# Both attentions with two FP32R parts on 32-row tiles, stacked on chip, each projection in the attention's own block

## The chip, the cores and the metric

The program runs on the 8 cores of one Trainium2 chip, all doing the same kind of work at once: cores 0 to 3 are one die, cores 4 to 7 the other. A core has TensorE (PE, its weight loads shown as PEld), VectorE (DVE), ScalarE (ACT), GpSimd (POOL) and SyncE (SP, here only the issuer of most DMAs). Each pair of cores shares a sequence of 1024 tokens. The metric is the device time of one execution in microseconds, that of the slowest core.

## The reference

Activations are 128 wide. Four stages follow each other, each a residual on a layer norm:

```python
x = x + _L0_attn_ref(_layernorm(x), ...)   # 16 heads of 8, RMS norm of q and k, 1024 keys, not causal
x = x + _L0_ffn_ref(_layernorm(x), ...)    # six layers of windowed attention and gated MLP
x = x + _L1_attn_ref(_layernorm(x), ...)   # latent of 64, 16 query heads of 8, ONE shared key/value head, causal
x = x + _L1_ffn_ref(_layernorm(x), ...)    # FP4-quantised gated MLP
```

The change touches the first and the third. The first computes `softmax(q k^T) v` for 16 heads on 1024 queries and 1024 keys and multiplies by `Wo`; the third does the same with one shared key and value head, `scale = 8 ** -0.5` and a causal mask, on the 512 queries (four tiles of 128) that a core owns.

## The kernel before

**The stages.** `full_attention` calls `project_heads` and `attend` (tag att0); then comes `local_transformer` (six layers, most of the time, untouched but for its layer norm); `multi_query_attention` calls `project_latent` and `attend` (tag att1); `fp4_mlp` ends the work. Each of these is one or more blocks: at a block's end all engines meet at a barrier. The page shows tiles of both attentions as `att_...`.

**Three BF16 parts in DRAM.** A query or key is split into three BF16 parts (high, middle, low; L234 to L245 and L266 to L271), which `project_heads` stores to DRAM (`q_parts`, `k_parts`, L154, L155) along with the values (`v_rows`, L151). `attend` reads them back in `load(g)` (L379 to L402) for each group `g` of four heads: three copies of each query part against the three key parts, 9 products of 8 rows, 72 rows, and three more rows that hold the negated row maximum in three parts (against rows of ones). So a score matmul contracts 75 rows: `QS` is `[75, QBLK, NGRP, 4, 512]`, `KS` `[75, KG, KH, 1024]`, both BF16. `project_latent` (L770 to L839) does the same for att1 with one key head.

**Steps and units.** A step `n` is a block of 512 queries and a group of four heads: 8 steps in att0, 4 in att1. A step has 8 units, one for each tile `i` of 128 keys. In a unit TensorE makes the scores of heads 0 and 1 into the two banks of `pS[0]`, those of heads 2 and 3 into `pS[1]` (L531), ScalarE takes the exponentials of two heads at once (L563, 128x1024), and `mix(i - 1)` multiplies the previous unit's exponentials by the values, four heads on four tiles of 32 columns (L520, F32). After the step `pZ` holds the sums and, in a row of ones, the denominators; ScalarE copies it (L565), and `invert` and `normalise` send the denominators through two small DMAs (L416, L418), a reciprocal (L611), a spread matmul into `pX` (L469) and a product (L616).

**The search for the maximum.** Before a step can start, its row maxima must be known. TensorE computes the scores once more with the queries as weights (L452, 32 matmuls of 512 keys a step in att0, 24 of mixed width in att1), into two banks `pM`, and VectorE reduces each (L633). Then `neg_max` (L637) is transposed (`turn`, L462), copied (L643), cut into three parts by POOL (L581 to L587) and placed into `QS` by three DMAs (`place_shift`, L410).

**The order by hand.** A list `aside` gives each unit of the search and each turn, normalisation and projection a slot; `beside` takes what is due between the score matmuls, after each head or pair of heads. The search runs `START` slots ahead of step 0:

```python
START, PER_STEP = NM + LATER + 12, NM + 1     # NM = 32 in att0, 24 in att1; LATER = 2
pe.wait_ge(max_read, max(at - 1, 0))          # maximum_scores: two banks
```

In att1 a mask is added by a BF16 matmul of 128 rows after each score (L534) and after each search matmul that reaches the diagonal (L455).

**SP's order.** SP issues `load(0)`, the weights, `load(1)`, `place_shift(0)`, `load(2)`, `load(3)`, and only then, for each step, `invert(n - 1)` and `place_shift(n + 1)` (L420 to L437). In att0 VectorE, ScalarE and POOL also carry a guest, the FP4 quantisation of the last stage's weights (L675 to L722); its loads are issued by POOL at the start of att0's block.

**Layer norms.** `layer_norm_all` (its lines L868 to L923), called ahead of the local layers, of att1 and of the MLP, spreads the row factors `rs` by a VectorE-made diagonal (L891) and one 512-column matmul with a tile of ones (L877); `project_heads` has its own copy of this (L210, L174).

Of the kernel before, what the change touches and what calls it, by code (L numbers as in the profile page):

```python
# [12 lines left out]
F32 = mybir.dt.float32  # L13
BF16 = mybir.dt.bfloat16
# [15 lines left out]
PARTS = 3  # L30
STACK = PARTS * PARTS * HD
# [50 lines left out]
def project_heads(nc, tag, d, XR, ident, ones, ones_mean, w, q_parts, k_parts, v_rows):  # L82

    with ExitStack() as ctx:
        sb, ps, sem, sem2 = alloc(ctx, nc, tag)  # L90
        cen = sb("cen", [P, 2, CH])
        sq = sb("sq", [P, 2, CH])
        ve = sb("ve", [P, 2, CH // P])
        rs = sb("rs", [P, 2, CH // P])
        rs_diag = sb("rs_diag", [P, 2, CH])
        xn = sb("xn", [P, 2, CH])
        mhalf = sb("mhalf", [P, 1])
        qk = sb("qk", [P, 2, 2, CH])
        qkn = sb("qkn", [P, 2, 2, CH])
        rest = sb("rest", [P, 2, 2, CH])  # L100
        hml = sb("hml", [P, 2, PARTS, 2, CH], BF16)
        vn = sb("vn", [P, 2, CH // P, P])
        sqqk = sb("sqqk", [P, 2, 2, CH])
        NMS = 2 * CH // P * HEADS
        ms = sb("ms", [P, 2, NMS])
        rms_sb = sb("rms_sb", [P, 2, NMS])
        rinv = sb("rinv", [P, 2, NMS])
        rinv_wide = sb("rinv_wide", [P, 2, 2, CH // P, P])
        w_sb = sb("w_sb", [P, 3 * P])
        bias = sb("bias", [P, 2])  # L110
        vbias = sb("vbias", [P, P])
        head_mean = sb("head_mean", [P, HEADS])
        gain = sb("gain", [P, 2])
        pA = [ps(f"pA{u}", [P, CH]) for u in range(2)]
        pQ = [ps(f"pQ{u}", [P, CH]) for u in range(2)]
        pK = [ps(f"pK{u}", [P, CH]) for u in range(2)]
        pV = [ps(f"pV{u}", [P, CH]) for u in range(2)]
        x_loaded, consts_loaded = sem2("x_loaded"), sem("consts_l")
        w_loaded, mhalf_set = sem("w_loaded"), sem("mhalf_set")
        mean_ready, cen_ready, sq_ready, var_ready = (sem2(n) for n in ("mean_r", "cen_r", "sq_r", "var_r"))  # L120
# [6 lines left out]

        def cols(u):
            return slice(u * CH, (u + 1) * CH)

        def square_cols(u):
            return sqqk[:, u].rearrange("p s n -> p (s n)")

# [151 lines left out]

# [1920 lines left out]
```

## Time and profile before

| | us |
|---|---|
| median of 3 runs | 1584.11 (1577.12 to 1584.51) |
| profiled execution, its own time | 1587.61 |
| its span, slowest core (core 5) | 1585.8 |
| spans of the other seven cores | 1563.1 to 1574.5 |
| PE, DVE, ACT, POOL busy on core 5 | 1313.5, 1224.5, 920.9, 868.9 |

The span runs from the first to the last instruction of a core; the execution's own time is 1.8 us longer. Busy time of an engine says little where stages differ, so the stages are read one by one: the granted TensorE clock (PEclk, 1.00 is 2.4 GHz and 0.50 is 1.2 GHz) and each engine's busy time in each stretch. A line of the timeline gives start, duration, engine, line of the kernel, operation and tiles, how many instructions are merged in it, and in brackets how long the engine had been idle and who ended that. F32 matmuls of 512 columns stand as two records each.

### The profile page before, as it was taken

Reading aid. Unit: us, or ns where it says so; the run is one execution under the profiler, and the core shown is the slowest. Engines: PE = TensorE matmul, PEld = TensorE weight load, DVE = VectorE, ACT = ScalarE, POOL = GpSimd, SP = SyncE. Lnnn points to the kernel's source line nnn. Section 1 sums busy time; section 2 is a strip of 40 time slices with the busy share of each in tenths; the row PEclk is TensorE's granted clock in tenths of the full one; section 3 lists DMA queues with packets and bytes.
Section 4 is the critical chain, followed back from the end, with each engine's and each line's share of the span. In section 5 each row is a group of like instructions: output and inputs, shape, how many; then the busy total and the mean of one; then the engine's idle time right before and its main releaser. Section 6 shows DMA issues by size and latency. Waiting matters only on the chain. (4 is left out here: it accounts for less than half of the span.)

```text
span 1585.8 us, 32268 instructions; the slowest of 8 cores (1563.1 to 1585.8 us)
## 1 busy us (share of the span) xinstructions
PE 1313.5 (83%) x12093; PEld 832.4 (52%) x12093; DVE 1224.5 (77%) x1958; ACT 920.9 (58%) x1583; POOL 868.9 (55%) x479
## 2 busy tenths in 40 slices
PE   6187999985689999999999999989999997649954
PEld 4011222212567777777777777777777775303422
DVE  3385776706899999999999999999999994256435
ACT  3014554553567777777777777777777773104622
POOL 0122243005878788878887888788877770000001
PEclk8557888897799999999999999999999998557975
DMA  1321000005234333443344345344543331010000
GB/s 39 101 63 38 2 1 2 2 2 155 52 97 119 98 95 94 115 91 94 94 118 88 94 95 118 88 94 98 123 86 85 87 89 37 2 47 17 3 1 7
DMA packets 250667, 108.38 MB, mean 68 GB/s; under 512 B 230015, under 2 KB 235727, under 8 KB 250098
## 3 DMA queue, kind: packets, MB, share of 16 engines
q1 hardware_dynamic: 250322, 105.73, 27.8%
q8 instruction: 98, 1.61, 0.4%
q0 software_dynamic: 192, 0.59, 0.1%
q14 instruction: 55, 0.45, 0.1%
HBM read 77.55 MB, written 28.13 MB: 67 GB/s over the span
## 5 line engine op out<-in xcount | busy, mean ns | idle before, releaser
L1509 POOL TENSOR_TENSOR lt_rn<-lt_ssg,lt_mhalf 128x16 f32<-128x16 f32 x96 | 301.8, 3144 | 26.4 <-DVE lt_ssg L1609 21.1
L633 DVE TENSOR_REDUCE att_row_max<-att_pM 128x1 f32<-128x512 f32 x352 | 220.7, 663 | 103.9 <-PE att_pM L452 85.1
L1517 POOL TENSOR_TENSOR lw_rot_c<-lw_qn,lt_tab_g 128x1024 f32<-128x1024 f32 x96 | 229.1, 2386 | 84.6 <-DVE lw_qn L1616 71.2
L563 ACT ACTIVATE att_PT<-att_pS 128x1024 f32<-128x1024 f32 (+3 forms) x192 | 168.0, 916 | 131.4 <-PE att_pS L531 102.0
L452 PE MATMUL att_pM<-att_KS,att_QS 75*128 75x512 bf16 x352 | 161.0, 465 | 80.9 <-DMA att_KS<-att_ones_row 37.1
L1616 DVE TENSOR_TENSOR lw_qn<-lt_raw,lt_rn 128x1024 f32<-128x1024 f32 x96 | 159.6, 1663 | 19.0 <-POOL lt_rn L1509 18.6
L1627 DVE TENSOR_TENSOR lt_rot_s<-lw_qn,lt_tab_g 128x512 f32<-128x512 f32 x192 | 170.8, 930 | 0.8
L581 POOL CAST att_shift_parts<-att_shift 16x128 bf16<-16x128 f32 x12 | 3.4, 280 | 286.4 <-DVE att_shift L643 286.4
L452 PEld LDWEIGHTS att_pM<-att_KS,att_QS 75*128 75x128 bf16 x352 | 36.5, 105 | 230.6 <-DVE att_row_max L633 117.7
L1187 PE MATMUL lt_pP<-lw_w_hi,lt_x_hi 128*128 128x512 f32 x288 | 140.4, 488 | 9.5 <-DVE lw_w_lo L1574 4.8
L1365 ACT ACTIVATE lt_raw<-lt_pP 128x512 f32<-128x512 f32 x192 | 114.2, 595 | 49.4 <-PE lt_pP L1189 46.7
L1533 POOL TENSOR_TENSOR lt_rot_s<-lt_rot_s,lw_rot_c 128x1024 f32<-128x1024 f32 x48 | 142.1, 2960 | 0.0
L531 PE MATMUL att_pS<-att_QS,att_KS 75*128 75x512 bf16 (+3 forms) x384 | 132.1, 398 | 3.3 <-ACT att_PT L563 3.1
L1246 PE MATMUL lt_pZ<-lw_v_blk,lt_ex_t 128*32 128x128 f32 x3072 | 105.3, 278 | 33.1 <-DVE lt_z_n L1664 31.7
L1601 DVE TENSOR_REDUCE lt_ss<-lt_sq 128x8 f32<-128x512 f32 x192 | 125.7, 674 | 0.6 <-ACT lt_sq L1367 0.5
L1367 ACT ACTIVATE lt_sq<-lt_pP 128x512 f32<-128x512 f32 x192 | 115.4, 601 | 4.5 <-DVE lt_ss L1601 4.5
L1246 PEld LDWEIGHTS lt_pZ<-lw_v_blk,lt_ex_t 128*32 128x32 f32 x3072 | 80.3, 110 | 67.8 <-issue 67.8
L1417 ACT ACTIVATE lw_k_t<-lt_pT 64x512 f32<-64x512 f32 x192 | 113.6, 592 | 3.9 <-PE lt_pT L1194 1.6
L1189 PE MATMUL lt_pP<-lw_w_hi,lt_x_lo 128*128 128x512 f32 x288 | 115.5, 401 | 0.0
L1188 PE MATMUL lt_pP<-lw_w_lo,lt_x_hi 128*128 128x512 f32 x288 | 115.2, 400 | 0.0
L1194 PE MATMUL lt_pT<-ident,lt_rot_s 128*128 128x128 f32 x768 | 101.7, 276 | 6.5 <-DVE lt_rot_s L1637 5.4
L520 PE MATMUL att_pZ<-att_PT,att_VS 128*32 128x512 f32 (+3 forms) x768 | 103.9, 617 | 2.1 <-ACT att_PT L563 2.1
(281 smaller groups left out, 2734.1 us busy)
## 6 DMA issues: line engine op xcount, KB each, us to landing
lw_v_blk<-lt_v SPq DMA_DIRECT2D x384, 128.0 KB, 3.9
lt_v<-lt_v_sb SPq DMA_DIRECT2D x48, 512.0 KB, 4.5
lw_stage<-l_wqkv SPq DMA_DIRECT2D x30, 256.0 KB
att_QS<-q_parts SPq DMA_DIRECT2D x36, 96.0 KB
lw_w_o<-l_wo SPq DMA_DIRECT2D x6, 512.0 KB, 6.1
att_KS<-k_parts SPq DMA_DIRECT2D x12, 192.0 KB
lw_w<-l_w SPq DMA_DIRECT2D x6, 341.0 KB, 4.9
lw_w<-l_w SPq DMA_DIRECT2D x6, 192.0 KB, 5.5
```

The costliest lines, as they stand in the source:

```text
L452: mm = pe.matmul(pM[at % 2][:, 0:width], QS[:, qb, g, j, qt * P:(qt + 1) * P], KS[:, kg, min(j, KH - 1), kh * CH:kh * CH + width], start=T ...
L531: mm = pe.matmul(pS[h][:, k, c0:CH], KS[:, kg, min(j, KH - 1), i * P:(i + 1) * P], QS[:, qb, g, j, c0:CH], start=True, stop=not causal)
L563: act.activation(PT[:, (2 * i + h) % 4, :, c0:CH], pS[h][:, :, c0:CH], ACT.Exp).then_inc(exps, 1)
L633: dve.tensor_reduce(row_max[:, j * QSLOT + qt, kh:kh + 1], pM[at % 2][:, 0:width], AX.X, ALU.max).then_inc(max_read, 1)
L1187: pe.matmul(pP[c % 2][:, :], x_hi[n % 2][:, :], w_hi[b][:, cols], start=True, stop=False)
L1246: mm = pe.matmul(pZ[w * WIN:(w + 1) * WIN, h * P:(h + 1) * P], ex_t[:, 4 * f + h, w * WIN:(w + 1) * WIN], v_blk[:, w, 4 * f + h], start=Tr ...
L1509: pool.tensor_tensor(rn[:, side], ssg[:, side], mhalf[:, :].to_broadcast([P, LH]), ALU.pow).then_inc(rn_ready, 1)
L1517: pool.tensor_tensor(rot_c[:, side], qn[:, side], bcast_mid(tab_g[:, 0, side, :], LH), ALU.mult).then_inc(rot_c_ready, 1)
L1533: pool.tensor_tensor(rot_s[:, 0], rot_s[:, 0], rot_c[:, 0], ALU.add).then_inc(rot_q_ready, 1)
L1601: dve.tensor_reduce(ss[:, side, 8 * half:8 * half + 8], sq[:, half].rearrange("p (h n) -> p h n", n=LD), AX.X, ALU.add).then_inc(ss_done, 1)
L1616: dve.tensor_tensor(qn[:, side], raw[:, side], bcast_last(rn[:, side], LD), ALU.mult).then_inc(qn_ready, 1)
L1627: mm = dve.tensor_tensor(rot_s[:, side, :, 32 * h:32 * h + 32], qn[:, side, :, 32 - 32 * h:64 - 32 * h], bcast_mid(tb, LH), ALU.mult)
```

## The change

The three BF16 parts become two FP32R parts, `high` and `low`, and nothing goes through DRAM. The four heads of a group lie on four tiles of 32 rows: three products (high by high, high by low, low by high) of 8 rows make 24 rows, two more hold the shift in two parts, the rest is zero. `QS` is `[128, QBLK, NGRP, 512]` and `KS` `[128, KG, 1024]`, both FP32R. They are built by TensorE: `stack(i)` multiplies a part by a 0/1 selection matrix (`select`, 32 rows by 128 columns, loaded from DRAM and copied to FP32R by VectorE) into a bank of `pS`, and ScalarE copies it, for keys with a bias that writes the ones. Att0 has 16 stacks, att1 has 6; three are needed for step 0's search, and the rest stand between its slots. The projections become sources of instructions inside `attend`'s block, using its PSUM banks; the values are written straight into `VS`. A third bank `pM` takes the place of `pX`, and normalisation and projection take slots in the same ring. The order inside a unit, the lead of the search and the order of the search's heads (2, 3, 0, 1) change. The diagonals of the layer norms go: four 128-column matmuls with `rs` broadcast as weights spread the factors. Score masks of att1 come after both heads of a pair.

```diff
@@ sizes, slots and tiles in attend @@
-    for j in range(GRP):
-        for qt in range(QSLOT):
-            keys = 2 * (qt + 1) * P if causal else SEQ
-            for kh in range(-(-keys // CH)):
+    for qt in range(QSLOT):
+        keys = 2 * (qt + 1) * P if causal else SEQ
+        for kh in range(-(-keys // CH)):
+            for j in (2, 3, 0, 1):
                 max_units.append((j, qt, kh, min(CH, keys - kh * CH), causal and (kh + 1) * CH >= keys))
+    SLOT_BANKS = 3
+    stacks = []
+    for qb in range(QBLK):
+        for g in range(NGRP):
+            if g < KG and qb == 0:
+                stacks += [(1, u, g) for u in range(KHALVES)]
+            stacks.append((0, qb, g))
...
-    START, PER_STEP = NM + LATER + 12, NM + 1
+    START, PER_STEP = NM + LATER + 10, NM + 1
...
-        QS = sb("QS", [STACK + PARTS, QBLK, NGRP, GRP, CH], BF16)
-        KS = sb("KS", [STACK + PARTS, KG, KH, SEQ], BF16)
-        VS = sb("VS", [P, KG, QT, KH, 32])
+        QS = sb("QS", [P, QBLK, NGRP, CH], F32R)
+        KS = sb("KS", [P, KG, SEQ], F32R)
+        VS = sb("VS", [P, QT, KG * KH, 32])
...
@@ SP: load(g) goes @@
-                for a in range(PARTS):
-                    sp.dma_start(QS[STACK + a:STACK + a + 1, qb, g].rearrange("o j (t q) -> o (j t) q", q=P),
-                                 shift_parts[:, a, :]).then_inc(shift_placed[n % 2], 16)
+                for a in range(2):
+                    sp.dma_start(QS[3 * HD + a:P:32, qb, g].bitcast(F32).rearrange("j (t q) -> j t q", q=P),
+                                 shift_parts[:, a, :].bitcast(F32)).then_inc(shift_placed[n % 2], 16)
...
-            load(0)
+            src["sync"](sp)
+            sp.dma_start(select_f[:, :, :], w["select"]).then_inc(select_loaded, 16)
+            sp.dma_start(ones_rows[:, :], d["c_ones_rows"]).then_inc(select_loaded, 16)
             sp.dma_start(wo[:, :, :], w["wo_pad"]).then_inc(w_loaded, 16)
             sp.dma_start(spread_den[:, :], w["spread_den"]).then_inc(w_loaded, 16)
...
-            load(1)
             place_shift(0)
-            load(2)
-            load(3)
             for n in range(NS_):
...
@@ TensorE @@
+            def stack(i):
+                side, u, g = stacks[i]
+                high, low, ready, count = src["parts"](side, u)
+                rows = slice(0, HD) if side and causal else slice(32 * g, 32 * g + 32)
+                bank = pS[i // 2 % 2][:, i % 2]
+                pe.wait_ge(ready, count)
+                pe.wait_ge(stack_read, max(i - 3, 0))
+                pe.matmul(bank, select[rows, 2 * side], high[rows], start=True, stop=False)
+                pe.matmul(bank, select[rows, 2 * side + 1], low[rows], start=False, stop=True).then_inc(stacked, 1)
...
-                pe.wait_ge(max_read, max(at - 1, 0))
-                mm = pe.matmul(pM[at % 2][:, 0:width], QS[:, qb, g, j, qt * P:(qt + 1) * P],
-                               KS[:, kg, min(j, KH - 1), kh * CH:kh * CH + width], start=True, stop=not diagonal)
+                pe.wait_ge(slot_read, max(at - SLOT_BANKS + 1, 0))
+                mm = pe.matmul(bank[:, 0:width], QS[rows_of(j), qb, g, qt * P:(qt + 1) * P],
+                               KS[rows_of(j), kg, kh * CH:kh * CH + width], start=True, stop=not diagonal)
...
-                    beside(SLOTS * i + 1)
                     for h in range(2):
                         pe.wait_ge(exps, max(2 * (n * NU + i) + h - 1, 0))
                         for k in range(2):
                             j = 2 * h + k
-                            mm = pe.matmul(pS[h][:, k, c0:CH], KS[:, kg, min(j, KH - 1), i * P:(i + 1) * P],
-                                           QS[:, qb, g, j, c0:CH], start=True, stop=not causal)
-                            if causal:
+                            mm = pe.matmul(pS[h][:, k, c0:CH], KS[rows_of(j), kg, i * P:(i + 1) * P],
+                                           QS[rows_of(j), qb, g, c0:CH], start=True, stop=not causal)
+                        if causal:
+                            for k in range(2):
                                 mm = pe.matmul(pS[h][:, k, c0:c0 + P], ident_b[:, :], mask[:, 0, i % 2 * P:(i % 2 + 1) * P],
                                                start=False, stop=True)
-                            if k == 1:
-                                mm.then_inc(scores, 1)
-                            if k == 0 or h == 1:
-                                beside(SLOTS * i + 2 + h + k)
+                        mm.then_inc(scores, 1)
+                        beside(SLOTS * i + 2 + 2 * h)
...
+            src["tensor"](pe)
+            pe.wait_ge(select_ready, 1)
+            for i in range(stacks_for[0]):
+                stack(i)
             if causal:
                 pe.wait_ge(masks_set, 2)
+            for i in range(stacks_for[0], len(stacks)):
+                run_aside(2 * (i - stacks_for[0] + 1))
+                stack(i)
             run_aside(START)
...
@@ ScalarE @@
+            src["scalar"](act)
+            act.wait_ge(select_loaded, 32)
+            for i, (side, u, g) in enumerate(stacks):
+                dst = KS[:, g, u * CH:(u + 1) * CH] if side else QS[:, u, g]
+                act.wait_ge(stacked, i + 1)
+                if side:
+                    act.activation(dst, pS[i // 2 % 2][:, i % 2], ACT.Identity, bias=ones_rows[:, :]).then_inc(stack_read, 1)
+                else:
+                    act.activation(dst, pS[i // 2 % 2][:, i % 2], ACT.Copy).then_inc(stack_read, 1)
...
@@ GpSimd: two parts of the shift @@
-                pool.tensor_tensor(shift_rest[:, :], shift[:, :], shift_parts[:, 0], ALU.subtract).then_inc(shift_r, 1)
-                pool.wait_ge(shift_r, n + 1)
-                pool.tensor_copy(shift_parts[:, 1], shift_rest[:, :]).then_inc(shift_mid, 1)
-                pool.wait_ge(shift_mid, n + 1)
-                pool.tensor_tensor(shift_parts[:, 2], shift_rest[:, :], shift_parts[:, 1], ALU.subtract).then_inc(shift_done, 1)
+                pool.tensor_tensor(shift_parts[:, 1], shift[:, :], shift_parts[:, 0], ALU.subtract).then_inc(shift_done, 1)
...
@@ VectorE, the order in attend @@
                 dve.wait_ge(w_loaded, 48)
                 dve.tensor_copy(mask[:, :, :], mask_f[:, :, :]).then_inc(masks_set, 1)
                 dve.tensor_copy(ident_b[:, :], ident[:, :]).then_inc(masks_set, 1)
+            src["vector"](dve)
             if guest:
                 guest_work["vector"](dve)
...
@@ the parts, in head_projection (was project_heads) @@
+            for s, src in ((1, pK[u]), (0, pQ[u])):
+                dve.scalar_tensor_tensor(out=qkn[:, u, s], in0=qk[:, u, s], scalar=gain[:, s:s + 1],
+                                         in1=src, op0=ALU.mult, op1=ALU.mult).then_inc(qkn_ready[u], 1)
+            for k, s in enumerate((1, 0)):
+                dve.wait_ge(hi_ready[u], k + 1)
+                dve.tensor_tensor(low[:, u, s], qkn[:, u, s], high[:, u, s], ALU.subtract).then_inc(lo_ready[u], 1)
...
@@ layer_norm_all @@
-                pe.wait_ge(diag_ready[u], 1)
-                pe.matmul(pA[u][:, :], ones[:, :], rs_diag[:, u], start=True, stop=True).then_inc(rs_spread[u], 1)
+                pe.wait_ge(rs_ready[u], 1)
+                for t in range(CH // P):
+                    mm = pe.matmul(pA[u][:, t * P:(t + 1) * P], rs[:, u, t:t + 1].to_broadcast([P, P]), ident[:, :],
+                                   start=True, stop=True)
+                mm.then_inc(rs_spread[u], 1)
```

In att1 `latent_projection` runs TensorE's latent of all tokens first, then that of the core's own queries, then keys, queries and values, with the parts made as above.

## Rows read from the trace of the kernel before

**Rows 1.** Spans and mean granted clock of two of the eight cores.
```profile
core 1: 1564.2 us, clock 0.899
...
core 5: 1585.8 us, clock 0.887
```

**Rows 2.** Busy time by stage, core 5: stretch, its us, engines' busy us (instructions), PEclk, DMA share, GB/s.
```profile
42.00:72.20 30.20, 0.00 (x0) 0.00 (x0) 4.73 (x7) 2.21 (x2) 6.15 (x6) 0.50 0.36 106
72.20:105.10 32.90, 27.67 (x48) 4.79 (x48) 29.58 (x48) 0.00 (x0) 7.46 (x10) 0.50 0.26 59
105.10:350.30 245.20, 227.68 (x1009) 56.26 (x1010) 145.25 (x240) 131.60 (x137) 55.96 (x71) 0.83 0.05 12
...
1372.60:1408.00 35.40, 9.86 (x28) 3.63 (x28) 7.89 (x13) 6.79 (x11) 0.88 (x3) 0.60 0.19 47
1408.00:1435.90 27.90, 24.21 (x66) 5.45 (x67) 21.73 (x39) 0.00 (x0) 1.39 (x4) 0.50 0.05 16
1435.90:1515.20 79.30, 75.72 (x620) 34.55 (x619) 38.49 (x71) 46.08 (x69) 4.18 (x12) 0.93 0.03 8
```

**Rows 3.** Timeline of core 1, 215 to 224 us: one unit of att0, clock 1.00.
```profile
216.20 0.39 PE L452 MATMUL att_pM<-att_KS,att_QS 75*128 75x512 bf16 x1
...
216.52 1.07 PE L520 MATMUL att_pZ<-att_PT,att_VS 128*32 128x512 f32 x8
...
217.52 0.39 PE L452 MATMUL att_pM<-att_KS,att_QS 75*128 75x512 bf16 x1
...
217.95 2.48 DVE L633 TENSOR_REDUCE att_row_max<-att_pM 128x1 f32<-128x512 f32 x4 [0.56 <-PE att_pM L452]
...
218.66 1.94 ACT L563 ACTIVATE att_PT<-att_pS 128x1024 f32<-128x1024 f32 x2 [0.98 <-PE att_pS L531]
...
219.62 1.06 PE L520 MATMUL att_pZ<-att_PT,att_VS 128*32 128x512 f32 x8
```

**Rows 4.** Timeline of core 5, 128 to 172 us: PE in a unit of att0 at clock 0.50.
```profile
152.62 1.94 PE L520 MATMUL att_pZ<-att_PT,att_VS 128*32 128x512 f32 x8
...
158.01 1.94 PE L520 MATMUL att_pZ<-att_PT,att_VS 128*32 128x512 f32 x8
```

**Rows 5.** Timeline of core 1, ACT: the copies of pZ that end att0's last three steps.
```profile
280.89 0.60 ACT L565 ACTIVATE att_z_sb<-att_pZ 128x512 f32<-128x512 f32 x1 [1.19 <-PE att_pZ L520]
305.49 0.60 ACT L565 ACTIVATE att_z_sb<-att_pZ 128x512 f32<-128x512 f32 x1 [1.19 <-PE att_pZ L520]
324.73 0.60 ACT L565 ACTIVATE att_z_sb<-att_pZ 128x512 f32<-128x512 f32 x1 [1.19 <-PE att_pZ L520]
```

**Rows 6.** Timeline of core 5, 128 to 172 us: SP's late shift of step 1 and TensorE behind it.
```profile
141.18 2.66 SPq L410 DMA_DIRECT2D att_QS<-att_shift_parts  x3
...
145.03 1.03 PE L452 MATMUL att_pM<-att_KS,att_QS 75*128 75x512 bf16 x2 [10.76 <-DMA att_QS<-att_shift_parts]
```

**Rows 7.** Timeline of core 5, 0 to 108 us: query norm, weight quantiser's end, the first 32 reductions.
```profile
35.81 0.74 DVE L234 SCALAR_TENSOR_TENSOR proj_qkn<-proj_qk,proj_gain,proj_pK 128x512 f32<-128x512 f32 x1
...
58.54 1.36 DVE L682 TENSOR_TENSOR att_fw_xn<-att_fw_raw,att_fw_inv 128x1152 f32<-128x1152 f32 x1
...
72.94 22.19 DVE L633 TENSOR_REDUCE att_row_max<-att_pM 128x1 f32<-128x512 f32 x32 [13.04 <-PE att_pM L452]
```

**Rows 8.** Timeline of core 5, PE, 500 to 505 us: two FP32R products of a local layer.
```profile
502.00 0.40 PE L1188 MATMUL lt_pP<-lw_w_lo,lt_x_hi 128*128 128x512 f32 x1
502.24 0.40 PE L1189 MATMUL lt_pP<-lw_w_hi,lt_x_lo 128*128 128x512 f32 x1
```

**Rows 9.** Timeline of core 5, 340 to 400 us: the diagonals of the layer norm ahead of the local layers.
```profile
364.45 5.38 DVE L891 TENSOR_SCALAR lt_ln_rs_diag<-ident,lt_ln_rs 128x128 f32<-128x128 f32 x8 [0.34 <-POOL lt_ln_rs L923]
```

**Rows 10.** Timeline of core 5, 1326 to 1446 us: the last store ahead of att1 and its first search matmul.
```profile
1391.18 0.42 SPq L779 DMA_DIRECT2D k_parts<-pl_k_hml  x1
...
1408.03 0.39 PE L452 MATMUL att_pM<-att_KS,att_QS 75*128 75x256 bf16 x1 [20.76 <-DVE att_ident_b L603]
```

More of the change, by code:

```diff
@@ L307, in attend @@
     NU, NM, ROWS = QT, len(max_units), GRP * QSLOT
+    SLOT_BANKS = 3
[5 more added lines that the diff above has]
+            stacks.append((0, qb, g))
+    stacks_for = [max(i for i, s in enumerate(stacks) if s in ((0, qb, g), (1, KHALVES - 1, min(g, KG - 1)))) + 1 for qb, g in steps]
     LATER = 2
@@ L842, in layer_norm_all @@
-def layer_norm_all(nc, tag, src, dst, ident, ones, ones_mean, shifted=False, guest=None):
+    own = sb("own", [P, 2])
+    part = sb("part", [P, 2, OWN])
+    xn_own = sb("xn_own", [P, OWN])
+    w_down = sb("w_down", [P, LAT])
+    w_q = sb("w_q", [LAT, P])
+    w_kv = sb("w_kv", [LAT, 2 * HD])
+    lat = sb("lat", [LAT, TOK])
+    lat_own = sb("lat_own", [LAT, OWN])
+    qn = sb("qn", [P, OWN])
+    kn = sb("kn", [HD, TOK])
+    q_high, q_low = sb("q_high", [P, OWN], F32R), sb("q_low", [P, OWN], F32R)
@@ L875, in _ @@
             for u in range(LANES):
[L876 to L877 removed]
+                pe.wait_ge(rs_ready[u], 1)
+                for t in range(CH // P):
+                    mm = pe.matmul(pA[u][:, t * P:(t + 1) * P], rs[:, u, t:t + 1].to_broadcast([P, P]), ident[:, :],
+                                   start=True, stop=True)
+                mm.then_inc(rs_spread[u], 1)
         @block.vector
@@ new lines, in full_attention, with source, multi_query_attention @@
+         "select": d["a0_select"]}
+    def source(sb, ps, sem, sem2, VS, lead):
+        return head_projection(nc, d, XR, ident, ones_mean, w, sb, ps, sem, sem2, VS, lead)
+    attend(nc, d, "att0", XR, ident, w, source, causal=False, guest=weight_quantiser(d, fp4_weights))
+def multi_query_attention(nc, d, XR, XQ, ident, ones_mean):
+    w = {"wo_pad": d["a1_wo_pad"], "causal": d["own_causal"], "spread_den": d["c_spread_den"], "select": d["a1_select"]}
+    with ExitStack() as ctx:
+        XN = ctx.enter_context(nc.sbuf_tensor("pl_XN", [P, TOK], F32))
+        layer_norm_all(nc, "pl_ln", XR, XN, ident, ones_mean)
+        def source(sb, ps, sem, sem2, VS, lead):
+            return latent_projection(nc, d, XN, XR, XQ, sb, ps, sem, sem2, VS, lead)
+        attend(nc, d, "att1", XQ, ident, w, source, causal=True)
```

745 lines of the change are left out of this document (338 added, 407 removed).

## The prediction

> **What bounds the kernel now.** First the spans: the slowest core, 5, lies 21.6 us behind core 1, at a lower mean clock [rows 1]. Then the stages of core 5 [rows 2]. The change can touch five of them: 30.2 us in which parts travel to DRAM and back and TensorE does nothing (42.0 to 72.2), 32.9 us in which only the search for the maxima runs, 245.2 us of att0's eight steps, 35.4 us ahead of att1, and 27.9 and 79.3 us of att1's search and steps. The local layers between them are nearly untouched.
>
> Inside a step the timeline decides. At the full clock a unit takes 219.62 - 216.52 = 3.10 us [rows 3]: the values' product holds TensorE for 1.00 us, and VectorE, with only two banks filled ahead, stands still for 0.56 us of it; then it needs 2.48 us for four reductions. At the half clock a unit takes 158.01 - 152.62 = 5.39 us [rows 4] and TensorE alone bounds it. The stage's mean clock of 0.83 [rows 2] means a third of its time at 1.2 GHz (1 - 0.5 x 0.34 = 0.83). At 2.4 GHz a step takes 305.49 - 280.89 = 24.6 us, the last one, without a search, 19.2 us [rows 5].
>
> **The change, term by term**, on the profiled execution's own 1587.6 us, 1.8 us over its span and 3.5 us over the median of the three runs.
>
> *Ahead of att0.* The last product of the query norm ends at 36.55 [rows 7]. Gone are the wait for a fifth load and the diagonals, 1 us. Two subtractions of some 0.7 us and the guest on VectorE follow (two instructions of 1.36 us, as the one shown, and three small ones: under 4 us); its loads now start some 35 us earlier and should have landed. Beside it run three stacks, six matmuls and three copies of some 0.6 us, hidden under the guest; if it were gone they would cost 1 us. The first reduction stands at 41.5 instead of 72.94 [rows 7]: -31 us. Ends: -33, without a guest's wait; -28, if the new 256 KB selection matrix is late.
>
> *The search ahead.* 32 reductions take 22.19 us, 0.69 each [rows 7]; back to back they take 2.48 / 4 = 0.62 [rows 3]. With three banks, 44 slots at 0.63 and 1.3 us for the rest make 29 us instead of 32.9: -4. TensorE at 1.2 GHz needs 44 x 0.43 = 19 us and 13 x 2 x 0.43 = 11 us for the other stacks, so it is level with VectorE. Ends: -5 and +3, without overlap.
>
> *Att0's steps.* The second step's shift waited behind two groups of loads on SP: issued at 141.18, while TensorE stood idle for 10.8 us [rows 6]. Those loads go, -11 us; `invert` and `place_shift` keep their order, and a shift takes two DMAs instead of three. What is late next is no DMA: a lead of ten slots is 6 us, and copy, two POOL operations and a landing need some 5.
>
> Score and search matmuls now lie on different row tiles. No row shows row tiles. The nearest is the product with the values: eight records on four column tiles of 32 pass in 1.00 us [rows 3], where 8 x 0.21 = 1.7 us is the least one after another. FP32R of 512 columns costs 0.24 us [rows 8], hardly above BF16. So four matmuls, two of scores and two of the search, need between 0.24 us (full overlap) and 0.96 us (none); I take 0.35, being nearest to the row with tiles. TensorE then needs 0.7 + 1.0 + 0.1 = 1.8 us a unit, ScalarE 1.94, VectorE 2.48 [rows 3]. VectorE becomes the bound: three filled banks are 1.86 us of work, more than the values' 1.0 us and the first fill behind it, so the 0.56 us go. A step costs VectorE 145.25 / 7 = 20.8 us [rows 2]; I add 0.6 us of small waits and 1.2 us at the step's edge, where two products of values and the last exponential stand in a row: 22.6 us at the full clock. At the half clock TensorE needs 1.1 + 1.94 + 0.1 = 3.1 us a unit, 28 us a step with its edge. With a third of the time at 1.2 GHz, as now, a step is about 25 us, and the last, bound by ScalarE at 8 x 1.94 + 2 = 17.5 us or by TensorE at 24, about 20. Together 7 x 25 + 20 = 195 instead of 245.2: -50 us, the 11 among them. Ends: 176 (all at 2.4 GHz, -69) and 220 (all at 1.2 GHz, -25).
>
> *Layer norms.* Ahead of the local layers the diagonals take VectorE 5.38 us [rows 9]; four small matmuls a lane take their place: -3 us, the weights' split on ScalarE being done soon after. The other two norms, without a guest: -0.5 together.
>
> *Ahead of att1.* From the last store at 1391.18 to the first search matmul at 1408.03 [rows 10] are 16.8 us of store, barrier and load. They go. In their place come three stacks, some 4 us at the half clock. VectorE now first waits for the masks, which SP issues behind two loads of 256 KB, and behind that wait stand the core's own tokens, for which TensorE's third latent product waits, and keys and queries behind it: 3 us. A barrier and the third part, 3 us, go too. -13 us. Ends -18 and -8.
>
> *Att1's search ahead.* 36 slots instead of 38, a third bank, 27.9 us [rows 2]: -4, between -8 and 0.
>
> *Att1's steps.* Here masks stand between the tiles: a BF16 matmul over all 128 rows after each pair of scores and after two thirds of the search matmuls. The row nearest to a change of tiles is the product with the values: it starts 0.32 us after the search matmul at 216.20 [rows 3], 0.10 more than 512 columns take. A step's matmuls, scores halved by overlap, sum to 2.2 + 4.3 + 3.6 (masks) + 5.0 (values) = 15.1 us, and some nine changes a unit add 72 x 0.10 = 7.2. Three such steps and a last one of 14 make 81 us; if no change cost anything, VectorE's and ScalarE's shares would set 65; at twice the price, with waits filling up, 95. I take 80 against 79.3: +0.5.
>
> The Trainium skill, TensorEngine Tiling (Array Packing), Key Properties, says that changing the tiling mode drains TensorE, while different tiles of one mode work independently. By that rule att1 pays the 7.2 us a step, att0 pays only at the values' product, as before. By the rows alone it could also be nothing.
>
> *The slowest core.* Core 1's time outside the part that ends att0 is 1564.2 - 325.3 = 1238.9, core 5's 1585.8 - 350.3 = 1235.5 [rows 1, 2, 5]. If VectorE sets the pace, the low clock of one core costs less and another becomes the last: +3.
>
> Sum: -31 - 4 - 50 - 3.5 - 13 - 4 + 0.5 + 3 = -102. 1587.6 - 102 = 1485.6; for a median, as much lower as the profiled one lies above it, 1483.
>
> **Rivals.** *The half clock takes over.* TensorE is busy for less of each microsecond (1.8 of 2.5 instead of 2.7 of 3.1), and the stretches with a busy share of 0.84 (the search ahead, 27.67 of 32.9) stand at 0.50 [rows 2]. For it: core 5 falls to 1.2 GHz even now. Against: the last, search-less step at the full clock in core 1 [rows 5]; and at the half clock TensorE is again full. Att0 takes 220, att1 10 more: 1518.
>
> *Full clock throughout.* As core 1 holds it now over three steps [rows 5]: 1464.
>
> *The masks' changes cost nothing.* 1468.
>
> *No overlap between row tiles.* A unit costs TensorE 8 x 0.24 + 1.1 = 3.0 us, as now; att0's steps stay at 245 - 11 = 234: 1483 + 39 = 1522. Only column tiles are shown to overlap.
>
> *Slower: each change of row tile drains, without overlap.* 512 matmuls in att0 and 224 in att1 at 0.10 each add 51 and 22 us to the last case: 1595. It decides from 0.09 us a matmul. Against it: the values' product changes its column tile at each record and loses next to nothing [rows 3]. That the change does not do what it says would show as loads at 42 to 72 us; nothing in the diff leaves them.
>
> **How the numbers follow.** Main case 0.50 (1465 to 1505), half clock 0.17, full clock 0.12, free masks 0.06, no overlap 0.11, drains 0.04. The terms' ends together give 1440 and 1549, but they hardly coincide; 1450 to 1530 takes in all cases but the slower one and the tails of each. A measurement here can tell some 0.5%, 8 us. Faster 0.95, same 0.01, slower 0.04.
>
> **What would show it.** Right: the first reduction at about 41 us; att0's first values' product near 72; reductions back to back over units of some 2.5 us; att0 over near 266; no SP wait before the second step; score matmuls of a pair starting within 0.1 us of each other; in att1 gaps of some 0.1 us around each mask. Wrong: pairs starting 0.24 us apart (no overlap), units of 3.1 us or more with clock 0.50 (half clock), PE waiting for shifts, or VectorE idle at each unit with three banks.

## The result, and the profile after

The changed kernel takes 1613.5 us (median of 4 runs, 1610.6 to 1615.9), the one before 1584.3 us on the same chip: a ratio of 1.0187 (95% interval 1.0143 to 1.0232). It is slower by 1.9%; forecast was 1483. Some executions of every kernel run slower, with the cores of a die at a lower clock; times and ratios here leave them out, while the expectations below quote medians of all (1573.9 us where the text has 1573.3, 1517.9 where it has 1512.6). The profiled execution took 1611.7 us, its slowest core, 2, 1609.8.

Stages of core 2, busy time of each engine, then PEclk, the DMA share and GB/s:

```profile
42.20:69.00 26.80, 25.70 (x69) 15.56 (x69) 26.58 (x46) 10.68 (x16) 5.01 (x6) 0.50 0.01 2
69.00:325.00 256.00, 226.80 (x1009) 65.49 (x1009) 141.58 (x243) 129.76 (x137) 53.04 (x59) 0.65 0.01 2
325.00:347.20 22.20, 13.78 (x45) 7.27 (x43) 6.14 (x11) 4.49 (x8) 9.51 (x6) 0.72 0.49 162
1344.60:1366.90 22.30, 15.99 (x34) 7.24 (x35) 5.33 (x11) 7.62 (x13) 0.88 (x3) 0.58 0.15 42
1366.90:1397.00 30.10, 29.75 (x66) 12.46 (x67) 18.87 (x35) 1.79 (x3) 0.72 (x2) 0.50 0.00 1
1397.00:1540.00 143.00, 142.28 (x624) 51.95 (x625) 41.26 (x76) 48.34 (x69) 2.17 (x6) 0.52 0.01 1
```

Against [rows 2], the steps of att0 begin 36 us sooner (69.0 for 105.1) and the stage ahead of att1 takes 22.3 us for 35.4. But att0's steps take 256.0 us for 245.2, at a clock of 0.65 for 0.83, and att1's take 143.0 for 79.3, at 0.52 for 0.93. The layer norm ahead of the local layers gives 3 us, att1's search costs 2 more, the end 1 less: -36 + 11 - 3 - 13 + 2 + 64 - 1 = +24, the spans' difference (1609.8 - 1585.8).

A unit of att0 at clock 0.50, timeline of core 2 (in these views lines of weight loads and of engines that the reading does not need are left out):

```profile
147.91 1.94 ACT L561 ACTIVATE att_PT<-att_pS 128x1024 f32<-128x1024 f32 x2 [2.56 <-PE att_pS L509]
...
148.63 0.79 PE L427 MATMUL att_pM<-att_KS,att_QS 32*128 32x512 f32 x1 [0.39 <-DVE att_row_max L635]
149.35 1.93 PE L499 MATMUL att_pZ<-att_PT,att_VS 128*32 128x512 f32 x8
151.21 0.79 PE L509 MATMUL att_pS<-att_QS,att_KS 32*128 32x512 f32 x2
151.22 1.21 PE L427 MATMUL att_pM<-att_KS,att_QS 32*128 32x512 f32 x3
151.81 0.62 PE L509 MATMUL att_pS<-att_QS,att_KS 32*128 32x512 f32 x2
152.09 2.48 DVE L635 TENSOR_REDUCE att_row_max<-att_pM 128x1 f32<-128x512 f32 x4 [1.62 <-PE att_pM L427]
152.83 0.79 PE L427 MATMUL att_pM<-att_KS,att_QS 32*128 32x512 f32 x1 [0.39 <-DVE att_row_max L635]
153.55 1.93 PE L499 MATMUL att_pZ<-att_PT,att_VS 128*32 128x512 f32 x8
```

The row tiles overlap: scores and searches start 0.01 us apart at 151.21. The unit still takes 153.55 - 149.35 = 4.20 us where 3.1 were forecast: 1.86 for the product, 1.23 for the four scores and three searches, 0.39 of wait, and 0.72 for the fourth search, which stands alone (0.43 for its 512 columns, 0.29 for the change to the product's tile). The matmuls keep their order: the fourth search matmul (152.83) waits for a bank that the first reduction frees, and the values' product stands behind it, though its exponentials were done at 149.85 (two of 0.97 us from 147.91). VectorE idles 1.62 us a unit, until the first search matmul behind the product is done. The same order at clock 1.00, core 4, gives 188.88 - 185.95 = 2.93 us instead of 2.48:

```profile
185.95 1.06 PE L499 MATMUL att_pZ<-att_PT,att_VS 128*32 128x512 f32 x8
186.94 0.50 PE L509 MATMUL att_pS<-att_QS,att_KS 32*128 32x512 f32 x2
187.72 2.48 DVE L635 TENSOR_REDUCE att_row_max<-att_pM 128x1 f32<-128x512 f32 x4 [0.86 <-PE att_pM L427]
188.46 0.49 PE L427 MATMUL att_pM<-att_KS,att_QS 32*128 32x512 f32 x1 [0.77 <-DVE att_row_max L635]
188.88 1.06 PE L499 MATMUL att_pZ<-att_PT,att_VS 128*32 128x512 f32 x8
```

A unit of att1 at clock 0.50, core 2:

```profile
1451.85 1.94 PE L499 MATMUL att_pZ<-att_PT,att_VS 128*32 128x512 f32 x8
1453.71 0.69 PE L509 MATMUL att_pS<-att_QS,att_KS 32*128 32x384 f32 x2
1454.33 0.39 PE L513 MATMUL att_pS<-att_mask,att_ident_b 128*128 128x128 bf16 x2
1454.65 0.79 PE L427 MATMUL att_pM<-att_KS,att_QS 32*128 32x512 f32 x1
1455.38 0.39 PE L430 MATMUL att_pM<-att_mask,att_ident_b 128*128 128x256 bf16 x1
1455.70 0.69 PE L509 MATMUL att_pS<-att_QS,att_KS 32*128 32x384 f32 x2
1456.32 0.39 PE L513 MATMUL att_pS<-att_mask,att_ident_b 128*128 128x128 bf16 x2
1456.64 0.79 PE L427 MATMUL att_pM<-att_KS,att_QS 32*128 32x512 f32 x1
1457.36 0.39 PE L430 MATMUL att_pM<-att_mask,att_ident_b 128*128 128x256 bf16 x1
1457.68 0.79 PE L427 MATMUL att_pM<-att_KS,att_QS 32*128 32x512 f32 x1
1458.41 0.39 PE L430 MATMUL att_pM<-att_mask,att_ident_b 128*128 128x256 bf16 x1
1458.73 1.51 PE L499 MATMUL att_pZ<-att_PT,att_VS 128*32 128x384 f32 x8
```

A search matmul of 512 columns is 0.43 us at this clock; its mask starts 0.73 us after it (1454.65 to 1455.38). After the mask's 0.21 us the next row tile waits till 0.32. So a masked group pays 0.30 + 0.11 us, and this unit has five. The two scores of a pair lie beside each other (0.62 us to their masks: 0.32 for 384 columns, 0.30 for the change), but no search lies beside them. Product 1.86, two pairs of scores 0.64, three searches 1.28, masks 1.05 and 2.05 of changes make the unit: 1458.73 - 1451.85 = 6.88 us.

### The profile page after: what moved, and what is told of

The parts are those of the page before. It is cut to its first block and busy times, and to the rows that moved or that the text cites. A ratio compares the mean times of both kernels' runs of the same rounds, so it can differ in the third digit from the quotient of the medians.

```text
span 1609.8 us, 32256 instructions; the slowest of 8 cores (1594.6 to 1609.8 us)
## 1 busy us (share of the span) xinstructions
PE 1399.7 (87%) x12179; PEld 894.6 (56%) x12179; DVE 1200.3 (75%) x1923; ACT 931.8 (58%) x1600; POOL 863.8 (54%) x455
## 3 DMA queue, kind: packets, MB, share of 16 engines
q8 instruction: 99, 1.62, 0.4%
## 5 line engine op out<-in xcount | busy, mean ns | idle before, releaser
L635 DVE TENSOR_REDUCE att_row_max<-att_pM 128x1 f32<-128x512 f32 (+1 forms) x352 | 214.8, 658 | 152.1 <-PE att_pM L427 92.9
L580 POOL CAST att_shift_parts<-att_shift 16x128 fp32r<-16x128 f32 x12 | 3.4, 279 | 376.4 <-DVE att_shift L645 376.4
L427 PE MATMUL att_pM<-att_KS,att_QS 32*128 32x512 f32 (+1 forms) x352 | 181.6, 685 | 25.2 <-DVE att_row_max L635 21.4
L1607 DVE TENSOR_TENSOR lw_qn<-lt_raw,lt_rn 128x1024 f32<-128x1024 f32 x96 | 156.2, 1627 | 17.3 <-POOL lt_rn L1500 17.1
L499 PE MATMUL att_pZ<-att_PT,att_VS 128*32 128x512 f32 (+3 forms) x768 | 140.8, 830 | 1.5 <-ACT att_PT L561 1.5
L427 PEld LDWEIGHTS att_pM<-att_KS,att_QS 32*128 32x128 f32 x352 | 74.1, 266 | 95.0 <-DVE att_row_max L635 79.6
L509 PE MATMUL att_pS<-att_QS,att_KS 32*128 32x512 f32 (+3 forms) x384 | 110.7, 609 | 3.1 <-ACT att_PT L561 3.1
L509 PEld LDWEIGHTS att_pS<-att_QS,att_KS 32*128 32x128 f32 x384 | 46.4, 258 | 118.2 <-issue 87.6
## 6 DMA issues: line engine op xcount, KB each, us to landing
lw_stage<-l_wqkv SPq DMA_DIRECT2D x30, 256.0 KB, 4.6
lw_qn<-l_wqkv SPq DMA_DIRECT2D x4, 256.0 KB, 4.3
```

What stands on the lines that cost most here:

```text
L427: mm = pe.matmul(bank[:, 0:width], QS[rows_of(j), qb, g, qt * P:(qt + 1) * P], KS[rows_of(j), kg, kh * CH:kh * CH + width], start=True, st ...
L499: mm = pe.matmul(pZ[32 * j:32 * j + 32, c0:CH], VS[:, i, kg * KH + min(j, KH - 1), :], PT[:, (2 * i + j // 2) % 4, j % 2, c0:CH], start=(i ...
L509: mm = pe.matmul(pS[h][:, k, c0:CH], KS[rows_of(j), kg, i * P:(i + 1) * P], QS[rows_of(j), qb, g, c0:CH], start=True, stop=not causal)
L635: dve.tensor_reduce(row_max[:, j * QSLOT + qt, kh:kh + 1], bank[:, 0:width], AX.X, ALU.max).then_inc(slot_read, 1)
L1607: dve.tensor_tensor(qn[:, side], raw[:, side], bcast_last(rn[:, side], LD), ALU.mult).then_inc(qn_ready, 1)
```

## The experiments

Lines of code shift a little from kernel to kernel; names of tiles do not. All kernels start from the changed one.

Ratios are to the kernel before on the same chip, medians in the text. "Steps" are from the first to the last copy of `pZ`, range over the eight cores; the clock is PEclk from 70 to 280 us.

| kernel | ratio (95% interval) | att0, 7 steps, us | att0 clock | att1, 3 steps, us |
|---|---|---|---|---|
| before | 1 | 190-215 | 0.75-0.85 | 53.6-53.7 |
| the change | 1.0187 (1.0143-1.0232) | 214-221 | 0.64-0.66 | 93-104 |
| e1_values_first | 1.0113 (1.0064-1.0162) | 200-209 | 0.67-0.74 | 99-101 |
| e2b_tall1 | 0.9807 (0.9755-0.9858) | 208-224 | 0.62-0.72 | 58.0 |
| e2_tall | 0.9713 (0.9661-0.9765) | 184-191 | 0.85-0.95 | 58.0 |
| e3_nomask | 0.9699 (0.9630-0.9769) | 219-229 | 0.60-0.66 | 50-52 |
| e4_fill | 0.9979 (0.9958-1.0000) | 187-193 | 0.83-0.87 | 89-101 |
| e7_split | 0.9633 (0.9599-0.9666) | 191-200 | 0.94-0.97 | 58-59 |
| e8_rowmask | 0.9797 (0.9759-0.9834) | 214-223 | 0.62-0.66 | 52-60 |
| e10_fill32 | 1.0202 (1.0160-1.0245) | 200-222 | 0.67-0.80 | 94-104 |
| e13_fillcol | 0.9953 (0.9919-0.9986) | 187-190 | 0.85-0.87 | 89-104 |
| e9_fill_tall1 | 0.9564 (0.9524-0.9604) | 187-201 | 0.78-0.87 | 58.0 |
| e11_fill_first | 0.9563 (0.9507-0.9618) | 187-193 | 0.86-0.89 | 58.0 |
| e12_fill3 | 0.9564 (0.9511-0.9617) | 189-201 | 0.80-0.90 | 58.0 |

### Att1: the masks between row tiles

Full-height tiles in att1 (e2b_tall1). Each head's keys lie among rows of zeros, made by four copies of a key stack and one memset; score and search matmuls use all 128 rows.

```diff
-        KS = sb("KS", [P, KG, SEQ], F32R)
+        TALL = causal
+        KS = sb("KS", [P, KG, GRP, SEQ] if TALL else [P, KG, 1, SEQ], F32R)
...
-                            mm = pe.matmul(pS[h][:, k, c0:CH], KS[rows_of(j), kg, i * P:(i + 1) * P],
-                                           QS[rows_of(j), qb, g, c0:CH], start=True, stop=not causal)
+                            mm = pe.matmul(pS[h][:, k, c0:CH], keys_of(j, kg, i * P, (i + 1) * P),
+                                           QS[height(j), qb, g, c0:CH], start=True, stop=not causal)
```

> The second attention alone goes on tiles of the full height (each head's 32 rows of keys among 96 rows of zeros), so that no matmul lies beside another and no mask changes the tile; the first attention stays as changed. Theory C: the row tiles are what keep the clock at 0.50 there, and their changes to the masks cost 0.30 + 0.11 us at that clock; with full tiles the granted clock goes back to 0.79 to 1.00, the steps of the second attention go from 143 us to about 80, and the time is 1545 to 1560. Rival D: the clock is low there because of what comes ahead of it or of FP32R's 32 rows of real data, not because of the tiles: the clock stays at 0.50 to 0.60, the steps take 130 us or more, and the time is over 1595.

It took 1551.2 us. Theory C held and rival D fell: 58.0 us on every core. Without masks (e3_nomask leaves out the matmuls of L430 and L513, and with them the causal mask):

> The changed kernel without the second attention's causal mask (its mask matmuls of the search and of the scores are left out, so nothing is masked): row tiles throughout with no change of tile inside a unit but for the values' product. If the changes of tile are what cost the second attention its 64 us, its steps fall from 143 to about 85 us at a clock that recovers, and the time is about 1555. If the clock stays at 0.50 because the matmuls are short row tiles, the steps still take 110 to 125 us (the masks and their changes, some 0.4 to 0.9 us a unit, go), and the time is 1590 to 1600.

1534.9 us (two executions, 1532.9 and 1537.0): the first case, 20 us below its figure, with 50 to 52 us over three steps. It doesn't say whether the masks' work or their tile counts. So e8_rowmask keeps their number and columns, and only their rows and contents (zeros) change:

```diff
-                                mm = pe.matmul(pS[h][:, k, c0:c0 + P], ident_b[:, :], mask[:, 0, i % 2 * P:(i % 2 + 1) * P],
+                                part = rows_of(2 * h + k)
+                                mm = pe.matmul(pS[h][:, k, c0:c0 + P], ident_b[part, :], no_mask[part, 0:P],
```

> The changed kernel with the second attention's mask matmuls on the same 32 rows as the matmul that they add to, with a mask of zeros (so the causal mask is left out), instead of on all 128 rows: the same number of matmuls and columns in the same places, but no change of tile between score and mask. If the changes of tile are what cost the second attention its time, its three steps between first and last z copy take 51 to 62 us at clock 0.80 or more, as without any masks (51 us), and the time is 1550 to 1560. If the masks' matmuls themselves, one more in the queue behind each score, take it (through the overlap that they break), the steps stay at 85 to 101 us at clock 0.50 to 0.60, and the time is 1585 to 1615.

1544.4 us, 6 below the range; seven cores took 52 to 54 us at a clock of 0.81 to 0.89 (1405 to 1450 us), core 5, at 0.65, 59.5. A unit of the same kind as above, at clock 0.50 too, core 7 of this run:

```profile
1420.54 1.94 PE L500 MATMUL att_pZ<-att_PT,att_VS 128*32 128x512 f32 x8
...
1422.41 0.69 PE L510 MATMUL att_pS<-att_QS,att_KS 32*128 32x384 f32 x2
1422.42 0.79 PE L428 MATMUL att_pM<-att_KS,att_QS 32*128 32x512 f32 x1
1422.43 0.68 PE L510 MATMUL att_pS<-att_QS,att_KS 32*128 32x384 f32 x1
1422.90 0.34 PE L515 MATMUL att_pS<-att_no_mask,att_ident_b 32*128 32x128 bf16 x3
1422.99 0.77 PE L428 MATMUL att_pM<-att_KS,att_QS 32*128 32x512 f32 x2
1423.02 0.43 PE L431 MATMUL att_pM<-att_no_mask,att_ident_b 32*128 32x256 bf16 x1
...
1423.93 0.87 PE L500 MATMUL att_pZ<-att_PT,att_VS 128*32 128x384 f32 x4
```

1423.93 - 1420.54 = 3.39 us instead of 6.88, with the same matmuls at the same clock. The changes of tile take 2.05 us of the difference, the lost overlap the rest. The Trainium skill, TensorEngine Tiling (Array Packing), Key Properties, says that a change of the tiling mode drains TensorE; the trace agrees, with 0.30 us ahead of each mask and 0.11 us behind it.

The clock follows too. The stretch 1405 to 1450 us of core 2 in the changed kernel, columns as above:

```profile
1405.00:1450.00 45.00, 45.00 (x187) 16.60 (x186) 15.73 (x28) 12.95 (x19) 0.73 (x2) 0.50 0.01 1
```

The same stretch in e8_rowmask:

```profile
1405.00:1450.00 45.00, 40.76 (x399) 17.55 (x398) 19.76 (x40) 28.00 (x46) 1.45 (x4) 0.89 0.02 3
```

And in e2b_tall1:

```profile
1405.00:1450.00 45.00, 45.00 (x354) 25.67 (x351) 29.19 (x58) 23.97 (x36) 1.56 (x5) 1.00 0.01 2
```

PE stands as busy for all 45.00 us in the first, at clock 0.50: its busy time holds the drains. Without them the same matmuls went at 0.89. The loss is thus double: at one clock this unit is twice as long, the one before it, with one masked search, 1.4 times (4.90 us for 3.40 in e8), and the clock is the lower one.

### Att0: the order in the queue, or the clock

The values' product ahead of the fourth search matmul (e1_values_first):

```diff
                         mm.then_inc(scores, 1)
-                        beside(SLOTS * i + 2 + 2 * h)
+                        beside(SLOTS * i + (3 if h else 2))
                     if i > 0:
                         mix(i - 1)
+                    beside(SLOTS * i + 4)
```

> Theory A: in the changed kernel the fourth search matmul of a unit waits in TensorE's queue for a bank that the reductions free, and the values' product stands behind it; so the exponential's end, the product and the wait for the bank follow each other, and a unit at clock 0.50 takes 4.20 us where the matmuls alone would fit in 2.9 to 3.2. With the values' product ahead of that matmul a unit of the first attention at clock 0.50 takes 3.0 to 3.3 us, its steps end 45 to 70 us sooner (the last z copy of the slowest core at 255 to 280 us instead of 324), and the time is 1545 to 1570. Rival B: the low clock alone makes the unit long, whatever the order in the queue: the unit stays at 4.0 to 4.3 us, and the time stays within 8 us of 1613. The second attention, where the clock is 0.50 and TensorE is bound by its own matmuls, stays at 140 to 145 us under both.

1598.7 us, between the two: B's unit held, its time did not, and A's unit and time fell. Core 0 at clock 0.50:

```profile
201.12 0.79 PE L427 MATMUL att_pM<-att_KS,att_QS 32*128 32x512 f32 x1
...
202.69 0.79 PE L427 MATMUL att_pM<-att_KS,att_QS 32*128 32x512 f32 x1 [0.34 <-DVE att_row_max L636]
...
203.41 1.94 PE L499 MATMUL att_pZ<-att_PT,att_VS 128*32 128x512 f32 x8
...
205.28 0.79 PE L427 MATMUL att_pM<-att_KS,att_QS 32*128 32x512 f32 x1
```

205.28 - 201.12 = 4.16 us: now three search matmuls follow the product at once and the wait stands before the last, still ahead of the next product. With three banks and four searches to a product, moving the product moves the wait. At clock 1.00 a unit took 2.70 us instead of 2.93. So the next edit split the product, on top of e2b_tall1 (e7_split):

```diff
                         beside(SLOTS * i + 2 + 2 * h)
-                    if i > 0:
+                        if i > 0 and not causal:
+                            mix(i - 1, range(2 * h, 2 * h + 2))
+                    if i > 0 and causal:
                         mix(i - 1)
```

> Against the run with full tiles in the second attention alone (1551.2 us), the first attention's values' product is split: heads 0 and 1 go after the first two search matmuls of a unit, heads 2 and 3 after the other two, so that between two pieces of it there are two search matmuls for three banks, and none waits in the queue for a reduction that has not begun. In the run with the values first, three search matmuls followed the product at once and the fourth still waited in front of the next product, so a unit at clock 0.50 stayed at 4.15 us. Theory A: it now takes 3.4 to 3.8 us (1.94 of product, 1.6 to 1.8 of the eight row-tile matmuls), the first attention's last z copy comes 15 to 35 us sooner than 303 to 323, and the time is 1520 to 1538. Rival: the changes between the tiles of the product and of the scores, now twice as many, take the gain back, and the time is within 6 us of 1551 or above.

1518.4 us, better than expected, and for another reason. At clock 0.50, core 6:

```profile
213.91 1.92 PE L509 MATMUL att_pZ<-att_PT,att_VS 128*32 128x512 f32 x4
215.77 0.79 PE L520 MATMUL att_pS<-att_QS,att_KS 32*128 32x512 f32 x2
215.77 0.79 PE L437 MATMUL att_pM<-att_KS,att_QS 32*128 32x512 f32 x2
216.50 1.92 PE L509 MATMUL att_pZ<-att_PT,att_VS 128*32 128x512 f32 x4
```

Half the product takes as long as the whole (1.86 us to the next matmul, for two heads as for four, on column tiles that run together). A unit at clock 0.50 is 2 x (216.50 - 213.91) = 5.2 us, longer than 4.20; at 1.00 it is 2.8 to 3.3. Theory A's unit of 3.4 to 3.8 fell. As units are no shorter, what gained some 30 us is the clock, at 0.94 to 0.97 with more for TensorE to do.

Work with no use does the same (e4_fill, and, on top of e2b_tall1, e9_fill_tall1):

```diff
+                        if h and i > 1 and not causal:
+                            beside(SLOTS * i + 3)
+                            for _ in range(2):
+                                pe.matmul(pZ[:, :], fill_w[:, :], fill_x[:, :], start=False, stop=False)
```

> The changed kernel with two more matmuls in each unit of the first attention, from the third unit of a step on: full height, BF16, weights of zero, 512 columns, accumulated into the values' bank, put ahead of the fourth search matmul, where TensorE waits for the reduction. They add work and nothing else: 0.86 us at clock 0.50 and 0.43 at 1.00, against an idle time there of 0.4 and more. If what keeps the clock low is that the array is used in short pieces and left idle between them, the granted clock of the first attention rises from 0.65 to 0.80 or more and its steps end sooner than 256 us in spite of the added work, with the time at 1590 or less. If the clock does not follow from that, the added work shows: the steps take 270 us or more and the time is over 1620.

1573.3 us: 1024 more columns a unit (zero weights) took 28 us off att0's seven steps. That is the clock and not shorter units. Core 4 at clock 1.00:

```profile
149.69 1.06 PE L500 MATMUL att_pZ<-att_PT,att_VS 128*32 128x512 f32 x8
...
152.62 1.07 PE L500 MATMUL att_pZ<-att_PT,att_VS 128*32 128x512 f32 x8
```

That unit takes 152.62 - 149.69 = 2.93 us, as in the changed kernel. On core 1 units mostly take 2.74 to 2.94 us at 1.00 and 4.0 to 4.7 at 0.50, where the changed kernel's take 2.80 to 2.94 and mostly 4.20; more of them run at 1.00. Two controls change the filler's shape, e10_fill32 to `fill_w[0:32, :], fill_x[0:32, :]`, e13_fillcol to `pZ[0:32, :], fill_w[:, 0:32]`:

> The run with the filling matmuls (1573.9 us, the first attention's last z copy at 281 to 290 us), but with the fillers on 32 of the 128 rows: same number, same columns, same place, same order. If it is TensorE's idle gap ahead of the fourth search matmul, and nothing else, that kept the clock low, these do as well: the last z copy at 280 to 292 us, the time within 6 us of 1574. If it matters how many of the array's rows the matmuls use, they do less: the clock of the first attention stays near 0.65, its last z copy comes at 310 us or later, and the time is over 1600.

> The run with the fillers (1573.9 us, clock of the first attention 0.83 to 0.87), with fillers of all 128 rows but 32 of the 128 columns of the array: same number, same 512 columns of data, same place in the queue. They lie on a tile of the kind that the values' product uses, so they can slide beside no row tile and fill the gap as those of full height did; the fillers of 32 rows slid in part beside a search matmul. If filled time is what raises the clock, it is 0.80 or more between 70 and 280 us and the time is within 8 us of 1574. If it is how much of the array is at work, the clock stays near 0.65 and the time is 1600 or more.

1614.2 and 1575.3 us. Fillers on a quarter of the array's columns gave the time and the clock of those on all. Fillers of 32 rows slid beside search matmuls and left half the gap on core 1. TensorE's waits for the reductions, core 1, 70 to 280 us (us in total, times, longest), in the changed kernel:

```profile
PE att_pM L427 <- DVE att_row_max L635: 19.4, 33, 0.8
```

In e4_fill:

```profile
PE att_pM L428 <- DVE att_row_max L643: 6.2, 13, 0.8
```

In e10_fill32:

```profile
PE att_pM L428 <- DVE att_row_max L643: 10.4, 18, 0.8
```

In e13_fillcol:

```profile
PE att_pM L428 <- DVE att_row_max L643: 6.3, 13, 0.8
```

On this core the clock goes with them: 0.65, 0.87, 0.67 and 0.87. Within e10_fill32 it does not: core 3 waits 11.3 us at a clock of 0.80 and takes 200 us, so neither of the two cases for the fillers of 32 rows holds on every core. The Trainium skill, TensorE: Matmul & The Clock Gate, "A second HAM failure mode: psum-queue depth-cycling", tells of short idle times between groups of matmuls that cycle through PSUM banks and make the clock swing between its levels. The trace agrees on the swing: stretches of 5 us in att0 of the changed kernel stand at 0.50 and at 1.00 by turns. Whether a filler of 32 rows that filled the gap would hold the clock was not tried, so gap and rows are not wholly told apart.

Full tiles in both attentions (e2_tall: the edit of e2b_tall1 with `TALL = True`; four tiles of the projections move into `PT`, `ZN` and `z_sb` for room):

> Both attentions on tiles of the full height, with everything else of the change kept (the parts, the stacking on chip, the projection in one block). Theory C: the clock of the first attention goes back to 0.80 or more, as with the 75 rows before, and its steps take 230 to 245 us from a start at 69 us instead of 256; those of the second attention about 80. The time is 1520 to 1540, 45 to 65 us below the kernel before, nearly all of it from the work ahead of the two attentions. Rival B (the order in the queue is what makes the first attention slow): full tiles give up the overlap, so the first attention stays at 250 to 265 us, and only the second gains: 1550 to 1565.

1535.1 us, as theory C has it. Att0's steps are the shortest of all (184 us on six cores, clock 0.94 to 0.95), but the first search matmul comes at 49.4 to 52.5 us (36.8 to 41.1 in the change), and with it the steps. On core 0 eight copies of key stacks, 5.51 us of ScalarE, stand ahead of it; the rest of that delay was not taken apart.

### Putting them together

> The fillers of full height in the first attention and full tiles in the second: if the two effects are independent, the first attention ends at 281 to 290 us and the second takes 58 us between its first and last z copy, so the time is 1574 less the 62 us that full tiles took off the changed kernel, 1508 to 1518, at or a little below the run with the split product (1518.4). If the gains share a part (the clock that the one leaves to the other), it is 1525 or more.

1512.6 us, the middle of the range: the two effects add up. Two cores took 201 us at a clock of 0.78; up to 175 us their best stretches stand at 0.81 where the other cores' stand at 1.00.

> The run with the fillers and full tiles in the second attention (1517.9 us), with the values' product ahead of the unit's fourth search matmul as well, and the fillers ahead of the third. In the run with the values first alone, a unit at clock 1.00 took 2.70 us instead of 2.93, and at 0.50 nothing changed. If the fillers hold the clock where they did (0.87 to 0.90 in the first attention), 40 to 50 units gain 0.2 us each and the time is 1505 to 1513. If the other order gives the clock less (the fillers and the other matmuls then stand in one row and the gap comes behind them), the gain is gone: 1515 to 1530.

> The run with the fillers and full tiles in the second attention (1517.9 us), with three fillers of full height a unit instead of two: 0.22 us more work at clock 1.00, of which TensorE's wait ahead of the fourth search matmul (0.22 us with two fillers) hides all. If the number of full-height columns is what holds the clock, it stays at 1.00 nearly throughout (0.87 with two), the first attention's last z copy comes 8 to 15 us sooner than 281 to 296 us, and the time is 1503 to 1512. If two were enough and the rest of the half clock has another cause (the turns between steps), nothing changes: 1515 to 1522.

1511.1 and 1514.9 us, at the same ratio as e9 within a thousandth. For e11 the clock held (0.86 to 0.89), but the order gave nothing that can be told; three fillers hold it no better than two (0.86 to 0.90 on six cores; 0.80 on the two with stretches at 0.81). The rest of the half clock lies at the turns between steps: in e4_fill, on every core, each stretch of 5 us below 0.95 between 95 and 285 us holds a copy of `pZ` or starts within 13 us behind one. What in the turn lowers the clock was not tried. These three kernels are 4.4% below the kernel before.

## Why the prediction was wrong

**Right.** The first reduction stands at 42.19 (41.5 forecast), the steps begin at 69.0 (70), the stage ahead of att1 gives 13.1 us (13), the layer norm 3. There is no DMA trip and no late shift of the second step, and row tiles of one kind overlap. Of the rivals, "no overlap" and "each change of row tile drains" therefore fell in att0.

**Att0's unit: the step "three filled banks are 1.86 us of work, more than the values' 1.0 us and the first fill behind it, so the 0.56 us go" failed.** The fourth search matmul waits in an in-order queue ahead of the product. At clock 1.00 the unit is 2.93, not 2.48, at 0.50 it is 4.20, not 3.1. The 3.1 was also too low by its own terms: two times 0.35 us of row tiles at the full clock would be 1.4 us at the half, not 1.1. With a third of the time at 1.2 GHz, a unit would then average 3.26 us instead of 2.66 (1 over the time-weighted rates): 64 units, +38 us.

**Att0's clock: "with a third of the time at 1.2 GHz, as now" failed.** It was 70% (clock 0.65), average 3.72 us: 64 x 0.46 = +29 us. The two make 67 us; measured are 256 - 195 = 61. The rival "the half clock takes over" named the mechanism, a TensorE that is at work for less of each unit, and was given 0.17 and 220 us. Its counter-argument, that at the half clock TensorE is full again, was the same wrong 3.1 us. VectorE idle at each unit, named as a sign against the forecast, is what the trace shows. In e4 and e13, which only added work, and in e7, which split the product, att0 became shorter as the clock rose while its units at either level did not; e1, which changed the order alone, gained some 0.7%. What of a unit the clock follows, the gap or the rows in use, stays open.

**Att1's steps: the price of a change of tile and, again, the clock.** 0.10 us was read at clock 1.00 [rows 3], at the values' product behind a matmul of 75 rows. Behind one of 32 rows the same change is already 0.20 at clock 1.00 (188.46 to 188.88 in the unit above, less 0.22 of columns), and a mask costs 0.41 us there and back at 1.2 GHz. The overlap of the scores that the sum had halved them for did come; the sum had every term at 2.4 GHz. The unit of 6.88 us would be some 3.4 us by its terms (4.83 / 2 + 5 x 0.20): 2.4 us of the miss are the clock, 1.05 the price. The steps took 143 us for 80, at 0.52. e8 isolates the changes: without them, 52 to 54 us over three steps instead of 100, as the clock comes back and the searches lie beside the scores too. The forecast's upper end for the stage, 95, had the price at twice 0.10 but not the clock's answer to it. The search ahead of att1 missed for the same reason: 30.1 us for 27.9, not 4 less; from its first matmul to the first values' product it is 38.7 us in the change and 26.0 in e8 (cores 0 and 4). The rival "the masks' changes cost nothing" lay on the wrong side.

**The slowest core** (+3) can't be judged from these runs.

## What to carry to other kernels

Faster pieces for TensorE are worth what they leave of its clock: where a change shortens its work inside a unit whose length another engine or a wait sets, work out the unit at 1.2 GHz too, and expect to be there. Keep matmuls that alternate in one tiling; a mask on 128 rows between tiles of 32 rows cost more than the tiles gave (100 us over three steps, 58 with full tiles). Before saying that a buffer hides a wait, write the in-order queue down across one product and find which instruction stands behind the one that waits.

## What was unexpected of the hardware

Two useless matmuls a unit made a stage 28 us shorter (0.65 to 0.87 of the clock). PE can stand as busy for 45.00 of 45 us at clock 0.50. Products with the values on two column tiles take as long as on four (1.86 us at 1.2 GHz, 0.98 at 2.4).
